# Reordering the first attention of a two-layer block and the weight rounding that runs beside it

**Profiler page.** The page is one execution under the profiler, slowest core; times in us unless marked ns, Lnnn a source line. Parts: engine busy times, 40 slices in busy tenths (PEclk is TensorE's granted clock), DMA queues, the critical chain, the costliest instruction groups (busy, mean ns, idle before and its releaser), DMA issues.

```text
span 73.4 us, 1318 instructions; the slowest of 8 cores (72.8 to 73.4 us)
## 1 busy us (share of the span) xinstructions
PE 62.4 (85%) x437; PEld 36.6 (50%) x437; DVE 48.1 (66%) x122; ACT 39.0 (53%) x142; POOL 26.7 (36%) x41
## 2 busy tenths in 40 slices
PE   5999959967775889999899799999799998998450
PEld 2334528634443457643375288776465553446120
DVE  0075898992863867996949963756899884074440
ACT  0610168792899837965249320399999910112300
POOL 6330030199998996007000020007949630002000
PEclk9999999999999999999999999999999999999985
DMA  0899999989995000000000000000000000000004
GB/s 4 256 86 143 200 390 379 392 200 123 249 373 205 33 0 4 0 0 0 0 9 0 0 0 0 0 0 0 0 9 0 0 0 0 0 0 0 0 0 143
DMA packets 2247, 5.87 MB, mean 80 GB/s; under 512 B 385, under 2 KB 833, under 8 KB 1986
## 3 DMA queue, kind: packets, MB, share of 16 engines
q1 hardware_dynamic: 1952, 5.65, 28.4%
q10 hardware_dynamic: 290, 0.15, 0.7%
HBM read 5.54 MB, written 0.26 MB: 79 GB/s over the span
## 4 chain that ended last, share of the span: by engine, by line
PE 28%; POOL 22%; DVE 19%; DMA 11%; issue 11%; ACT 3%; SPq 1%; DVEq 1%; ACTq 0%; POOLq 0%
DMA wf<-in_wf 11%; PE SC L335 5%; POOL wt L894 5%; POOL wu L896 5%; PE SC L212 4%; POOL ws L886 4%; PE O L319 3%; POOL wq L903 3%; POOL wm L891 2%; PE PT L231 2%; DVE bn L601 2%; POOL rs L864 2%; DVE nmax L666 2%; DVE probt L677 2%; PE PT L465 2%
## 5 line engine op out<-in xcount | busy, mean ns | idle before, releaser
L666 DVE TENSOR_REDUCE nmax<-SC 128x4 f32<-128x512 f32 x16 | 10.8, 683 | 3.8 <-PE SC L212 3.6
L487 ACT ACTIVATE prob<-SC,nmax 128x128 f32<-128x128 f32 x32 | 11.4, 461 | 2.8 <-DVE nmax L666 2.8
L231 PE MATMUL PT<-w,prob 128*128 128x128 f32 x56 | 9.1, 285 | 2.6 <-ACT prob L485 2.0
L677 DVE COPY probt<-PT 128x512 f32<-128x512 f32 x14 | 9.6, 682 | 2.4 <-PE PT L231 2.3
L864 POOL TENSOR_TENSOR rs<-ve,halfm 128x1 f32<-128x1 f32 x4 | 2.5, 622 | 22.4 <-DVE ve L605 22.4
L869 POOL TENSOR_TENSOR prob<-prob,prec 128x512 f32<-128x512 f32 x7 | 7.2, 1039 | 7.9 <-DVE prec L671 7.9
L487 ACT ACTIVATION_READ_ACCUMULATOR prob<-SC,nmax 128x1 f32 x32 | 9.3, 301 | 0.0
L231 PEld LDWEIGHTS PT<-w,prob 128*128 128x128 f32 x56 | 5.9, 140 | 6.6 <-ACT prob L485 3.4
L485 ACT ACTIVATE prob<-SC,nmax 128x128 f32<-128x128 f32 x32 | 9.0, 410 | 0.0
L188 PE MATMUL SC<-warm_src 128*128 128x512 bf16 x19 | 7.2, 537 | 0.9 <-POOL warm_src L906 0.9
L212 PE MATMUL SC<-k,q 64*128 64x256 f32 x32 | 4.5, 401 | 1.8 <-ACT prob L485 1.0
(11 more groups left out here) (170 smaller groups left out, 116.4 us busy)
## 6 DMA issues: line engine op xcount, KB each, us to landing
wf<-in_wf SPq DMA_DIRECT2D x2, 512.0 KB, 8.8
wq<-in_wq SPq DMA_DIRECT2D x1, 1024.0 KB, 11.0
wo<-in_wo SPq DMA_DIRECT2D x1, 1024.0 KB, 15.9
wkv<-in_wkv SPq DMA_DIRECT2D x1, 512.0 KB, 10.7
wlow<-in_wlow SPq DMA_DIRECT2D x1, 272.0 KB, 15.8
x<-in_x SPq DMA_DIRECT2D x1, 256.0 KB, 3.0
ctxn<-in_ctxn SPq DMA_DIRECT2D x1, 256.0 KB, 8.6
ctxt<-in_ctxt SPq DMA_DIRECT2D x1, 256.0 KB, 10.9
```

The lines of the kernel that those rows point to most:

```text
L231: last = pe.transpose(probt_bank(n, h), prob[:, n % P_BUFS, h, :], ident)
L487: last = act.activation(out, src, ACT.Exp, bias=nmax[:, n, h:h + 1], accum_out=psum_[:, n - BANKS, h:h + 1])
L666: dve.tensor_reduce(nmax[:, n, :], SC[n % S_BANKS][:, :].rearrange("p (h j) -> p h j", h=BH), AX_X, ALU.max, negate=True).then_inc(S["nmax ...
L677: dve.tensor_copy(probt[:, n % 2, :], PT[n % T_BANKS][:, :]).then_inc(S["probt"], 1)
```

**Timings so far.**

| | before |
|---|---|
| time, median of 3 runs | 75.32 us (75.27 to 75.43) |
| the profiled execution's own time, and its span | 75.17 us, 73.4 us |
| spans of the 8 cores | 72.8 to 73.4 us |
| busy PE / DVE / ACT / POOL | 62.4 / 48.1 / 39.0 / 26.7 us |
| exponentials of the first attention (ACT L485), 32 | 9.0 us, 410 ns each |
| weight rounding on POOL: L894 and L896, 3 each | 3.8 us and 3.8 us, 1273 and 1269 ns each |
| weight scaling on POOL: L886, 4 | 2.8 us, 692 ns each |
| row maxima (DVE L666), 16 in both attentions | 10.8 us, 683 ns each |

**Reference program.**

```python
x = x + tanh(g_xattn[0]) * L0_xattn(layernorm(x), ctx)   # 4 windows of 128 columns, 8 heads of 8, softmax, gelu
x = x + tanh(g_ffn[0])   * L0_ffn(layernorm(x))          # x and w rounded to fp8, product, rounded to fp8
x = x + tanh(g_xattn[1]) * L1_xattn(layernorm(x), ctx)   # 32 query heads, 8 key/value heads, softmax
x = x + tanh(g_ffn[1])   * L1_ffn(layernorm(x))          # 8 low-rank experts, softmax router

# L0_xattn: q = Wq x + bq, k = Wk x + bk, val = Wv ctx + bv, per window of 128 columns and head:
attn = softmax(where(mask > 0, q^T k / sqrt(8), -1e9)); o = gelu(attn val^T); out = (Wo o + bo) * mask
# L0_ffn: q_w = clip(w / weight_scale, -448, 448).astype(float8_e4m3fn), the same for x and for the output
```

**Patch.** The query product of the first attention is made in three pieces (window 0, window 1, windows 2 and 3) in place of two. TensorE's list has the second score pair right behind the first, and the pair of blocks 6 and 7 behind `values(1)`. ScalarE's list has `weight_size(0)` ahead of `probs(1)`, the copy of the values behind `probs(2)`, and each `out0_copy(w)` one block later. VectorE takes `row_max(2)` and `row_max(3)` earlier, `keys0(3)` later, and makes `identb` early. GpSimd scales chunk 3 before it rounds chunk 2 and clips chunk 3 before the second root. Five warm-up products stand where eight stood.

```diff
-        K0P, Q0P, V0P, KV1 = [A, O], [PT[1], PT[0]], A, O
+        K0P, Q0P, V0P, KV1 = [A, O], [PT[1], PT[0], PT[1]], A, O
...
+        def query_cols(n):
+            return slice(n * P, (n + 1) * P) if n < 2 else slice(HALF, DM)
...
-                    pe.wait_ge(S["q0"], min(w, 1) + 1)
+                    pe.wait_ge(S["q0"], min(w, 2) + 1)
...
-                if n == 0:
-                    pe.wait_ge(S["q0"], 2)
+                if n < T_BANKS:
+                    pe.wait_ge(S["q0"], n + 2)
...
             pe.wait_ge(S["xln0"], 2)
+            queries0_mm(1)
             keys0_mm(1)
             score_pair(0)
-            queries0_mm(1)
             score_pair(2)
+            queries0_mm(2)
...
-                if n % 2 == 0 and n + S_LEAD < BANKS:
-                    score_pair(n + S_LEAD)
+                if n == 0:
+                    score_pair(S_LEAD)
                 if n == 4 or n == 6:
                     out0_flip(n // 2 - 2)
                 if n > 0:
                     values(n - 1)
+                if n == 2:
+                    score_pair(n + S_LEAD)
...
-            warm(8, A)
+            warm(5, A)
...
             probs(0)
+            queries0(2)
+            weight_size(0)
             probs(1)
+            probs(2)
+
             act.wait_ge(S["zeroed"], 6)
             act.wait_ge(S["v0_mm"], 1)
...
-            weight_size(0)
-            for n in range(2, BANKS):
-                probs(n)
-                if n in (2, 4, 5):
-                    weight_size(n // 2 if n < 5 else NCH - 1)
-                if n % 2 == 1:
-                    out0_copy(n // 2 - 1)
+            probs(3)
+            weight_size(1)
+            probs(4)
+            out0_copy(0)
+            probs(5)
+            weight_size(2)
+            probs(6)
+            out0_copy(1)
+            weight_size(3)
+            probs(7)
+            out0_copy(2)
...
-                dve.wait_ge(S["ws"], c + 1)
+                dve.wait_ge(S["ws"], NCH)
...
             row_max(1)
+            row_max(2)
             keys0(2)
+            row_max(3)
+            dve.tensor_copy(identb[:, :], ident).then_inc(S["identb"], 1)
+            probt_copy(0)
+            keys0(3)
...
-            row_max(2)
-            keys0(3)
-            row_max(3)
-            probt_copy(0)
...
-            dve.wait_ge(LD["w0"], 16)
-            dve.tensor_copy(identb[:, :], ident).then_inc(S["identb"], 1)
...
-            for c in range(NCH - 1):
+            for c in range(NCH - 2):
                 weight_scale(c)
                 weight_round(c)
                 weight_clip(c)
+            weight_scale(NCH - 2)
             weight_scale(NCH - 1)
+            weight_round(NCH - 2)
+            weight_clip(NCH - 2)
+            weight_clip(NCH - 1)
             root(1)
-            weight_clip(3)
```

More of the change, by code:

```diff
@@ L141, in flamingo_block @@
         S = {n: sem(n) for n in """warm_set zeroed wq1_mean wmean mud wlow_mean wlow_c rsb_mm rsb mrow bn mv ve rs gain inv fac lim bqs identb erow
-             xln0 k0_mm q0_mm k0 q0 v0_mm v0 kv1_mm v1 k1b ws wa wm wt wu wu_dve wq8 wq1
+             xln0 k0_mm q0_mm k0 q0 v0_mm v0 kv1_mm v1 k1b ws wa wm wt wt_dve wu wu_dve wq8 wq1
              scores nmax probs probs_half prec prec_half norm norm_half probt_mm probt_mm_half probt pv
@@ L309, in queries0_mm @@
             def queries0_mm(n):
-                at = patches(n)
+                at = query_cols(n)
                 mm(Q0P[n][:, at], w0[:, WQ0:WQ0 + P], xln0[:, at], start=True, stop=True).then_inc(S["q0_mm"], 1)
@@ L503, in queries0 @@
                 act.wait_ge(S["q0_mm"], n + 1)
-                at = slice(0, P) if n == 0 else slice(P, DM)
+                at = query_cols(n)
                 act.activation(q0[:, at], Q0P[n][:, at], ACT.Identity, bias=bqs[:, 0:1], scale=float(DH0) ** -0.5)\
@@ L679, in weight_round @@
             def weight_round(c):
-                dve.wait_ge(S["ws"], c + 1)
+                dve.wait_ge(S["ws"], NCH)
                 dve.wait_ge(S["wa"], c + 1)
                 dve.scalar_tensor_tensor(out=wt[:, c, :], in0=wa[:, c, :], scalar=FP8_FLOOR, in1=ws[:, c, :],
-                                         op0=ALU.max, op1=ALU.subtract).then_inc(S["wt"], 1)
-                dve.wait_ge(S["wt"], c + 1)
+                                         op0=ALU.max, op1=ALU.subtract).then_inc(S["wt_dve"], 1)
+                dve.wait_ge(S["wt_dve"], 1)
                 dve.scalar_tensor_tensor(out=wu[:, c, :], in0=wa[:, c, :], scalar=FP8_FLOOR, in1=wt[:, c, :],
```

**Forecast.** The prediction took two chains meeting at `y0`, weight rounding (later by 0.7 us) and attention, as the bound. Attention's 1.4 us plus 0.7 us made 2.1 us less: 73.3 us, range 72.7 to 74.1.

**After the run.** Faster: a run takes 3.7% less time than it did.

| | before | after |
|---|---|---|
| time, median of 4 runs each | 75.36 us (75.27 to 75.43) | 72.54 us (72.50 to 72.75) |
| ratio, 95% interval | | 0.963, 0.961 to 0.965 |
| the profiled execution's own time, and its span | 75.17 us, 73.4 us | 72.75 us, 71.0 us |
| spans of the 8 cores | 72.8 to 73.4 us | 70.1 to 71.0 us |
| busy PE / DVE / ACT / POOL | 62.4 / 48.1 / 39.0 / 26.7 us | 61.4 / 48.5 / 39.4 / 26.7 us |

A forecast was written before the change was run, and what follows sets the result against it.

The forecast's parts named there:

- The weight chain is the later of the two by 0.7 us: At `y0`: earlier magnitude, chunk 3 scaled sooner and the moved cast take weight rounding off the path, gaining 0.7 us.
- its wait of 1.61 us closes because the two orders are turned round: ScalarE's first output copy: idle 1.61 us because `values(1)` queued behind a score pair waiting for `probs(3)`; reordering closes it.
- The attention ends 1.4 us earlier: First attention, ahead of `y0`: closed ScalarE wait and earlier score pair, less added costs, put at 1.4 us gain.
- Its own parts, 1.61 and 0.4 us against 0.4, 0.2 and 0.5 us: Attention: ScalarE's wait, earlier `probs(0)`; against third query copy, more product before the first score pair, later `row_max(4)`.
- the early second pair: TensorE's second score pair earlier: `probs(0)` starts some 0.4 us sooner, the 384-column query copy no longer ahead of it.
- The ways to the other side: VectorE's fuller early list delays transposed blocks, or shorter warm-up drops TensorE's clock before the fp8 product: 75.7 us; slower 0.03.
- three warm-up products fewer: TensorE, behind `y0`: about 0.7 us less warm-up work lets TensorE keep up with the earlier chain.

The follow-up runs named there:

- the weight part alone: Kernel before plus early `weight_size(0)`, new GpSimd scaling and clipping order, early `identb` cast and five warm-ups, attention's orders as before: 73.90 us, ratio 0.980.

**Why the prediction was wrong, and the main cause.**

The forecast was 73.3 us, 72.7 to 74.1, from two terms: 1.4 us by which the attention ends earlier, and 0.7 us by which VectorE takes up `y0`, its first step on the product with Wo, sooner behind it. Measured were 72.54 us. The direction held, the frame of two chains that meet at `y0` held, and so did the smaller term; both the size and the reason of the larger term were off, and a third term was missing. By the traces the gain is 1.81 us for the end of the attention, 0.6 us for the weight chain and 0.28 us behind `y0`.

**The main cause.** Two chains met at `y0`, and the change shortened both. Before it, the weight chain on GpSimd was the later one, because GpSimd stood 3.87 us for the magnitude of chunk 0, which ScalarE made only behind two blocks of exponentials and a copy. With the magnitude ahead of the second block, GpSimd's rounding starts 2.26 us earlier. With the old rounding order and only that lead, `y0` started 2.26 us earlier too, and the kernel took 73.05 us. With lead and rounding order both undone, and the attention's part kept, `y0` started 0.16 us later than before and the kernel took 76.58 us, although gelu, the end of the attention, came 3.06 us earlier. So no part of the gain comes without the weight part. Either half of it brings most: with the new scaling order and the magnitude put back alone, the kernel took 72.27 and 72.64 us, though in both kernels VectorE's rounding was still what `y0` waited for. The attention's part is the second condition: the weight part alone on the kernel before brought 1.5 us (73.90 us), and the attention's part then 1.4 us more.

**"The weight chain is the later of the two by 0.7 us, leaves the path, and VectorE waits for the attention alone."** Right, and near its size: the distance from gelu to `y0` went from 2.16 to 1.55 us, 0.6 us. In the changed kernel `y0` starts 0.12 us behind the first half of the product with Wo, on all eight cores; before it was 0.7 us behind it, and directly behind VectorE's rounding of chunk 3. But the rounding left the path by 0.1 us only. When one score pair was put back in TensorE's list and the attention ended 0.47 us earlier, `y0` gained 0.13 us: VectorE's rounding then fell onto GpSimd's clip of chunk 2, and its first half took 1.11 us for 0.69.

**"ScalarE paces the blocks, and its wait of 1.61 us closes because the two orders are turned round."** This is the step that failed. The wait closed, by ScalarE's own order and not by TensorE's: with TensorE's alone put back ScalarE waited 0.05 us, with its own alone 1.1 us. And its closing is worth 0.2 us at most: with ScalarE's order alone put back the kernel took 72.78 us. With both orders put back ScalarE waits 1.20 us there, its exponentials end 0.88 us later, and gelu starts at the same time as in the changed kernel (19.09 and 19.08 us): 72.55 us. That is so with the rest of the change in place; on the kernel before, the two orders were not tried by themselves. After the change VectorE's list of maxima and copies sets the end of the attention. When it stood 0.76 us for late scores, with the early score pair undone, all that follows came 0.74 us later (73.41 us). When it had no cast, and its 128x1 product `fac` was not stretched by GpSimd, gelu came 0.99 us earlier.

**"The attention ends 1.4 us earlier."** It ended 1.81 us earlier, and this is the term that was mis-sized. Its own parts, 1.61 and 0.4 us against 0.4, 0.2 and 0.5 us, come to 0.9 us and not to 1.4 us, and the 1.61 us among them was worth next to nothing; that the term came as near as it did is luck. By the runs, the attention's own orders make gelu 3.06 us earlier when the weight part is left out, and the weight part takes 1.25 us of that back: 0.99 us went with the cast and the order of the rounding, the rest with the magnitude of chunk 0 in ScalarE's list. The sum had neither. The parts don't add: on the kernel before, the same weight part made the attention end 0.59 us earlier, as the magnitude filled a gap in which ScalarE had waited for the values' product (0.12 us left of 0.74). Of the attention's own part, the early second pair was undone by itself: 0.74 us, where the sum had 0.4 us, though the first exponentials did start 0.42 us sooner, as it said. What makes up the rest of the 3.06 us wasn't taken apart: the copy of the values and the magnitude of chunk 1 each one block later, and `keys0(3)` later, are among it.

**What was missing: 0.28 us behind `y0`.** The diff moves the clip of chunk 3 ahead of the second root, and so off VectorE's `ya`. `ya` took 0.87 us beside it and 0.49 us without; with the clip alone put back it took 0.76 us on all cores, the steps behind it came 0.19 us later, and the kernel took 72.88 us. The trace of before had this row; the prediction priced the clip's new place nowhere.

**The ways to the other side.** Both named mechanisms exist. VectorE's fuller early list does hold blocks up: without the cast and with `fac` in the clear, the attention is 1.0 us shorter, but then GpSimd's scaling is what `y0` waits for. TensorE's clock did not fall in the changed kernel (1.00 from 27 to 38 us, on all eight cores), where the chain came 2.7 us sooner together with the shorter warm-up. With the chain late again and five warm-ups, TensorE stood 3.62 us, its clock was granted at 0.50 afterwards on the slowest core, and `y0` to `x2`, the end of the fp8 step, took 0.7 us longer. What three warm-up products fewer are worth in the changed kernel is not shown: no run has eight of them there.

**What to carry to other kernels.**

When two chains meet with less than a microsecond between them, the cure of the later one alone is worth the distance between them, and what else it moves; the cure of the other alone is worth nothing. Here the weight part alone brought 1.5 us, 0.6 of it the distance and 0.6 an attention that it shortened too, the attention's part alone nothing, and both 2.8 us. Follow both back to their first long wait and price the change as the later of two ends, and not as a sum of waits closed. And a part is not worth the same in every kernel: the weight part made the attention 0.59 us shorter on the old orders and 1.25 us longer on the new ones. A wait on a busy engine is worth closing only while that engine is the one that sets the end; ask which engine takes over once it is closed, here VectorE. And when work of GpSimd is moved, read which VectorE instructions it leaves and which it lands on.

**What was not expected of the hardware.**

VectorE and GpSimd took turns, down to the smallest instruction. On core 6 of the kernel after, `fac` (128x1, two inputs in SBUF) started at 14.54 us and ended at 15.64, and GpSimd's `wu` ran from 14.36 to 15.63: 1.10 us on VectorE in place of 0.15, at 1.09 to 1.10 us on all eight cores. VectorE's cast of 128x128 took 0.22 us with GpSimd idle, in the kernel with the magnitude of chunk 0 put back; it took 0.56 us in the kernel after and 1.29 us with the early score pair undone, each time ending 0.08 us behind GpSimd's instruction beside it, on all eight cores. GpSimd's own 1.27 us became 1.58 to 1.78 us when VectorE's rounding was there first. The row maxima, which read PSUM, kept their 0.67 to 0.69 us beside the same work of GpSimd throughout. The Trainium skill, "SBUF — State Buffer", section "Who interferes with whom", lists casts, copies and operations with two SBUF inputs among those that contend and `tensor_reduce` as one that never does on this chip; the rows agree.
